# A two-layer graph kernel: two passes in one block, an earlier softmax chain, wider sums

### Which function is being tuned?

```python
q, k, vv = heads(x * SCALE), heads(x2), heads(v)
scores = jnp.where(adj > 0, einsum('hnd,hmd->hnm', q, k), -9e15)
x = layernorm(x + einsum('hnm,hmd->hnd', softmax(scores, -1), vv))
h = (x @ W_w.T + W_b).reshape(N, H, D)
s_src, s_dst = einsum('bhd,d->bh', h, a[:D]), einsum('bhd,d->bh', h, a[D:])
e = leaky_relu(s_src[:, None, :] + s_dst[None, :, :], 0.2)
e = jnp.where(adj[:, :, None] == 0, -1e9, e)
h2 = einsum('ijh,jhd->ihd', softmax(e, 1), h)
x = layernorm(x + elu(h2))
```

### What was edited?

Both passes stand in one block. SyncE, ScalarE and VectorE read the flag inside the first pass, ahead of their last stages; TensorE and GpSimd read it where they did. In the second layer the stages from the scores to the turned-back weights of a group rank before the previous group's products and divisions. In the first layer two neighbouring batches of products are summed over the head columns by one instruction where the first of them has two chunks.

```diff
 def edge_stages(layer, g):
     n, rank = layer * NG + g, 100 * layer + g
+    early = rank - (1.3 if layer else 0.3)
...
-        put("DVE", 0.65, rank, ("score", 1, g), ...)
+        put("DVE", 0.65, early, ("score", 1, g), ...)
...
-    put("PE", 0.7, rank - 0.3, ("turn", layer, g), ...)
-    put("DVE", 2.2 if g == BIG_GROUP else 1.5, rank - 0.3, ("scan", layer, g), ...)
-    put("ACT", 0.35, rank - 0.3, ("exp", layer, g), ...)
-    put("PE", 0.5, rank - 0.3, ("back", layer, g), ("exp", layer, g))
+    put("PE", 0.7, early, ("turn", layer, g), ...)
+    put("DVE", 2.2 if g == BIG_GROUP else 1.5, early, ("scan", layer, g), ...)
+    put("ACT", 0.35, early, ("exp", layer, g), ...)
+    put("PE", 0.5, early, ("back", layer, g), ("exp", layer, g))

 def general_pass(...):
-        block = ctx.enter_context(nc.Block())
...
-            with sp.If(sp.value_load(needed, min_val=0, max_val=1) > 0):
+            with sp.If(seen["sp"] > 0):
...  (the same for act and dve)

 def edge_pass(...):
-        block = ctx.enter_context(nc.Block())
...
                 elif stage[0] == "out":
+                    if k == NT - 1:
+                        seen["sp"] = sp.value_load(needed, min_val=0, max_val=1)
...  (act ahead of the last "emit", dve ahead of the last "refine")
-                        for i, (c0, m) in some:
-                            dve.wait_ge(s("queries_read"), plan.batch0[0, g] + i + 1)
-                            ins = v.tensor_reduce(score[:, n % 2, 1 + c0:1 + c0 + m, :]..., by_head(prod[:, i % 2, 0:m * C]), AX_X, ALU.add)
-                            ...
+                        i, (c0, m) = some[-1]
+                        dve.wait_ge(s("queries_read"), plan.batch0[0, g] + i + 1)
+                        if len(some) == 2 and some[0][1][1] == 2:
+                            c0, m, products = some[0][1][0], m + 2, prod[:].rearrange("p i c -> p (i c)")[:, 0:(m + 2) * C]
+                        else:
+                            products = prod[:, i % 2, 0:m * C]
+                            if len(some) == 2:
+                                st.did(v.tensor_reduce(score[...], by_head(prod[:, 0, 0:C]), AX_X, ALU.add))
+                        ins = v.tensor_reduce(score[:, n % 2, 1 + c0:1 + c0 + m, :]..., by_head(products), AX_X, ALU.add)

 def resnorm_gnn(...):
+            with nc.Block() as block:
+                seen = edge_pass(nc, block, ...)
+                general_pass(nc, block, ..., seen)
```

More of the change, by code:

```diff
@@ L327, in edge_stages @@
         else:
-            put("DVE", 0.65, rank, ("score", 1, g), ("copy_src", g), ("gather", 1, (plan.q0[g] + plan.C[g] - 1) | 1), ("turn",) + divmod(n - 2, NG))
+            put("DVE", 0.65, early, ("score", 1, g), ("copy_src", g), ("gather", 1, (plan.q0[g] + plan.C[g] - 1) | 1), ("turn",) + divmod(n - 2, NG))
             scores = ("score", 1, g)
@@ L334, in edge_stages @@
         one_before = bank_before(plan, n)
-        put("PE", 0.7, rank - 0.3, ("turn", layer, g), scores, one_before and ("weigh",) + where[one_before - 1], listed(NQ - 1) if n == NG - 1 else None)
-        put("DVE", 2.2 if g == BIG_GROUP else 1.5, rank - 0.3, ("scan", layer, g), ("turn", layer, g), last_pens("copy_pens", g), ("exp",) + divmod(n - 1, NG) if n else None)
-        put("ACT", 0.35, rank - 0.3, ("exp", layer, g), ("scan", layer, g), ("back",) + divmod(n - 1, NG) if n else None)
-        put("PE", 0.5, rank - 0.3, ("back", layer, g), ("exp", layer, g))
+        put("PE", 0.7, early, ("turn", layer, g), scores, one_before and ("weigh",) + where[one_before - 1], listed(NQ - 1) if n == NG - 1 else None)
+        put("DVE", 2.2 if g == BIG_GROUP else 1.5, early, ("scan", layer, g), ("turn", layer, g), last_pens("copy_pens", g), ("exp",) + divmod(n - 1, NG) if n else None)
+        put("ACT", 0.35, early, ("exp", layer, g), ("scan", layer, g), ("back",) + divmod(n - 1, NG) if n else None)
+        put("PE", 0.5, early, ("back", layer, g), ("exp", layer, g))
         for i, (c0, m) in enumerate(plan.batches[layer, g]):
@@ L426, in bank_before, with general_pass @@
     return plan.batch0[divmod(same[-1] + 1, len(GROUPS))] if same else 0
-def general_pass(nc, x, xT, adj, kT, v, wT, w_b, a, out, sdT_dram, needed, out_stored):
+def general_pass(nc, block, x, xT, adj, kT, v, wT, w_b, a, out, sdT_dram, needed, out_stored, seen):
     N, C = x.shape
@@ L602, in _ @@
         def _(act):
-            with act.If(act.value_load(needed, min_val=0, max_val=1) > 0):
+            with act.If(seen["act"] > 0):
                 for stored in out_stored:
@@ L645, in _ @@
         def _(dve):
-            with dve.If(dve.value_load(needed, min_val=0, max_val=1) > 0):
+            with dve.If(seen["dve"] > 0):
                 for stored in out_stored:
@@ L728, in _, with edge_pass @@
                     last.then_inc(norm_ready, 1)
-def edge_pass(nc, x, adj, kv, w_nat, wT, w_b, a, out, table, needed, out_stored):
+def edge_pass(nc, block, x, adj, kv, w_nat, wT, w_b, a, out, table, needed, out_stored):
+    seen = {}
     N, C = x.shape
@@ L1264, in _ @@
                     k = stage[1]
+                    if k == NT - 1:
+                        seen["act"] = act.value_load(needed, min_val=0, max_val=1)
                     act.wait_ge(s("refined"), k // 2 + 1)
@@ L1626, in _ @@
                                             ring[:, at:at + m, 0:C], ALU.mult).then_inc(s("queries_read"), 1)
-                        for i, (c0, m) in some:
-                            dve.wait_ge(s("queries_read"), plan.batch0[0, g] + i + 1)
[L1629 to L1633, removed]
+                        i, (c0, m) = some[-1]
[5 more added lines that the diff above has]
+                            if len(some) == 2:
+                                st.did(v.tensor_reduce(score[:, n % 2, 1 + some[0][1][0]:1 + c0, :].rearrange("p c h -> p (c h)"), by_head(prod[:, 0, 0:C]), AX_X, ALU.add))
+                        ins = v.tensor_reduce(score[:, n % 2, 1 + c0:1 + c0 + m, :].rearrange("p c h -> p (c h)"), by_head(products), AX_X, ALU.add)
+                        if i == len(plan.batches[0, g]) - 1:
+                            ins.then_inc(s("scores_ready"), 1)
+                        else:
+                            st.did(ins)
                     else:
@@ L1716, in _ @@
                     two = slice(j % 2 * 2, j % 2 * 2 + 2)
+                    if j == NT // 2 - 1:
+                        seen["dve"] = dve.value_load(needed, min_val=0, max_val=1)
                     dve.wait_ge(s("guess_ready"), j + 1)
@@ L1735, in _ @@
                     st.wait()
-                    v.tensor_scalar(needed, bad_sum[:], 0.0, None, ALU.is_gt)
+                    st.did(v.tensor_scalar(needed, bad_sum[:], 0.0, None, ALU.is_gt))
+                    st.wait()
+    return seen
 N_BELOW = 2
@@ L1746, in resnorm_gnn @@
         with nc.semaphore("out_stored_even") as even, nc.semaphore("out_stored_odd") as odd:
-            edge_pass(nc, x, adj, kv, w_nat, wT, w_b, a, out, table, needed[:], [even, odd])
-            general_pass(nc, x, xT, adj, kT, v, wT, w_b, a, out, sdT_dram, needed[:], [even, odd])
+            with nc.Block() as block:
+                seen = edge_pass(nc, block, x, adj, kv, w_nat, wT, w_b, a, out, table, needed[:], [even, odd])
+                general_pass(nc, block, x, xT, adj, kT, v, wT, w_b, a, out, sdT_dram, needed[:], [even, odd], seen)
 def kernel(x, adj, L0_gnn_x2, L0_gnn_v, L1_gnn_W_w, L1_gnn_W_b, L1_gnn_a):
```

### What did one profiled run look like?

One profiled execution on the slowest core, in us unless ns is written; L12 is line 12 of the kernel. 1 busy time (PEld: TensorE's weight loads), 2 busy tenths in 40 slices (PEclk: granted clock), 3 DMA queues, 4 the chain that ended last, 5 costly groups with the idle time before them and its releaser, 6 DMA issues. The chain is left out here.

```text
span 398.9 us, 5506 instructions
## 1 busy us (share of the span) xinstructions
PE 239.3 (60%) x1394; PEld 170.6 (43%) x1394; DVE 304.9 (76%) x884; ACT 165.3 (41%) x473; POOL 214.7 (54%) x327
## 2 busy tenths in 40 slices
PE   0315868663766567746984979770332970768750
PEld 0214645342544445534763747540221750545530
DVE  2997899989999989999899858588414493686771
ACT  5432446642067326653453243530020076275452
POOL 7264565555741676681257851117777777776000
PEclk9999979776596669986997789986585797597885
DMA  7969566662783594570027350003444455445101
GB/s 298 391 143 287 209 219 183 215 248 73 207 264 119 195 312 124 160 217 10 17 64 207 91 149 34 30 28 96 111 111 110 110 137 133 138 116 149 40 28 32
DMA packets 24516, 57.93 MB, mean 145 GB/s; under 512 B 6592, under 2 KB 14912, under 8 KB 22432
## 3 DMA queue, kind: packets, MB, share of 16 engines
q0 software_dynamic: 10032, 31.77, 28.7%
q1 hardware_dynamic: 14448, 25.77, 18.4%
HBM read 53.20 MB, written 4.33 MB: 144 GB/s over the span
## 5 line engine op out<-in xcount | busy, mean ns | idle before, releaser
L1048 POOL DMA_INDIRECT e_ring<-in_kv,e_col_i x78 | 78.6, 1007 | 40.8 <-issue 22.7
L1048 POOL DMA_INDIRECT e_ring<-table,e_col_i x78 | 74.9, 961 | 26.1 <-issue 23.6
L1420 PE MATMUL e_po<-e_weighted,e_sel_edges 128*128 128x264 f32 x158 | 46.3, 445 | 8.7 <-DVE e_weighted L1688 8.6
L1496 DVE MAX8 e_raw<-e_search 128x8 bf16<-128x256 bf16 (+1 forms) x88 | 41.6, 514 | 1.2
L1420 PEld LDWEIGHTS e_po<-e_weighted,e_sel_edges 128*128 128x128 f32 x158 | 33.6, 221 | 17.7 <-DVE e_weighted L1688 11.2
L1366 PE MATMUL e_pq<-e_left,e_sel_rows 128*128 128x256 bf16 x156 | 38.0, 341 | 0.0
L1141 ACT ACTIVATE e_search<-e_search 128x2048 bf16<-128x2048 int32 x16 | 30.6, 1912 | 14.2 <-DVE e_raw L1496 7.1
L1688 DVE TENSOR_TENSOR e_weighted<-e_ring,e_pc 128x528 f32<-128x528 f32 (+1 forms) x42 | 26.8, 677 | 3.6 <-PE e_pc L1394 2.2
L1420 PE MATMUL e_po<-e_left,e_search 128*128 128x264 f32 x84 | 27.8, 492 | 2.5 <-DVE e_left L1688 2.5
L1625 DVE TENSOR_TENSOR e_prod<-e_pq,e_ring 128x512 f32<-128x512 f32 (+1 forms) x40 | 25.4, 670 | 4.5 <-PE e_pq L1366 3.3
L1366 PE MATMUL e_pq<-e_xres,e_sel_rows 128*128 128x256 bf16 x78 | 26.7, 342 | 0.3 <-DVE e_prod L1625 0.2
(11 more groups left out here) (221 smaller groups left out, 605.6 us busy)
## 6 DMA issues: line engine op xcount, KB each, us to landing
e_search<-in_adj SPq DMA_DIRECT2D x16, 1024.0 KB, 6.0
table<-e_hx SPq DMA_DIRECT2D x16, 136.0 KB, 1.8
e_ring<-in_kv SPq DMA_DIRECT2D x1, 2112.0 KB, 13.3
out<-e_prod SPq DMA_DIRECT2D x16, 128.0 KB, 2.1
e_ring<-in_kv,e_col_i POOLq DMA_INDIRECT x78, 3.9
e_ring<-table,e_col_i POOLq DMA_INDIRECT x78, 2.9
e_xres<-in_x SPq DMA_DIRECT2D x2, 512.0 KB, 7.2
e_xres<-in_x SPq DMA_DIRECT2D x3, 256.0 KB, 9.0
```

The lines of the kernel that those rows point to most:

```text
L1048: nc.gpsimd.indirect_dma_start(out=rings[layer][:, q % RING[layer], :], out_offset=None, in_=kv if layer == 0 else table, in_offset=bass.I ...
L1420: last = nc.tensor.matmul(po[n % 2][:, 0:CV], selection(layer, q, 1)[:, 0, :], weighted[plan.weighed_into(b)][:, j * CV:(j + 1) * CV], sta ...
L1496: last = v.max(raw[:, i * TOP:(i + 1) * TOP], segs[:, i])
```

### How fast was the old version?

| what | value |
|---|---|
| time, median of 3 runs | 401.18 us (400.74 to 403.07) |
| the profiled execution | 400.63 us, its span 398.9 us |
| VectorE (DVE) busy | 304.9 us, 76% of the span |
| TensorE (PE) busy | 239.3 us, 60% |
| GpSimd (POOL) busy | 214.7 us, 54% |
| ScalarE (ACT) busy | 165.3 us, 41% |
| one store of the output, issue to landing | 2.1 us (median) |
| last instruction counted as busy (ScalarE) ends at | 392.86 us |

### Faster or slower?

New time over old: 0.9877, so faster.

The changed kernel takes 397.6 us (median of 4 runs, 395.43 to 398.9) against 402.09 us of the kernel before (4 runs, 400.74 to 403.07): 0.9877 of it, 95% interval 0.984 to 0.9913, about 4.9 us (the two medians differ by 4.5 us).

A forecast was written before the change was run, and what follows sets the result against it. GpSimd's 78 row gathers were taken to set the second layer's pace, with the tail the larger part to gain. Gains of 4.8 (tail), 1.7 (end) and 1 us (first layer) summed to 7.5 us: 393.7 us, range 390.0 to 398.0.

The forecast's parts named there:

- 4.8, nothing and 1.7 us: Second layer's tail: summing starts 4.8 us earlier, stretch behind it unchanged at 6.9 us, end of the span 1.7 us shorter.
- 1 us in the first layer: First layer, VectorE: 40 sums become about 20, some 2.5 us less work, counted as 1 us gained.
- near 377.5 us: Tail, TensorE: last group's summing starts at 377.5, not 382.28, after finishing the previous group; 4.8 us gained.
- the gathers 1.3 us earlier: Second layer, GpSimd: ranking the weights' chain ahead removes a 1.3 us wait, so the gathers come 1.3 us earlier.
- the 3.5 us assumed: Tail: delay from a last gather's start to landed data, 3.5 us in the 88-row group, applied to the last group.
- The rival forecast: Second layer: VectorE waits for late gathers, 2 us a group over three groups, 401 to 404 us; no separate chance given.
- the 6.9 us behind the summing unchanged: Tail, behind the last group's summing on TensorE: this stretch was claimed to stay at 6.9 us.
- The long wait of GpSimd: Second layer: GpSimd stopped once, 1.3 us, before a gather needing an earlier group's weights; the new order should remove it.
- 1.7 us off for the second block and the late reads: End of the span: of 6.0 us behind ScalarE's last instruction, the last store takes 2.1; 1.7 us of the rest goes.
- a fixed 0.14 us out of each narrow sum: First layer, VectorE: each sum of 0.674 us (0.409 for half the columns) has about 0.14 us fixed cost.

### Why was the prediction right in direction and too large?

The forecast was 393.7 us, 7.5 us gained; the change gained about 4.9 us, and the time lay inside the range. **The gain comes from two parts of the change.** The new order of the second layer alone brought the time to 0.9893 of the kernel before, and shortened the stretch from the last gather to ScalarE's last instruction from 25.34 to 21.49 us. One block with early flag reads alone brought 0.993, and shortened the end of the span, behind ScalarE's last instruction, from 6.04 to 2.68 us. Both intervals leave out 1, and the two figures multiply to 0.982; both parts together brought 0.9811, and 0.9773 with ScalarE's flag read moved. The third part, the wider sums, gave no gain that a run shows: alone they measured 1.0014 (0.9979 to 1.0048), and the whole change stood at 0.9877 and 0.9861, above both kernels without them.

In the two profiles the span went from 398.9 to 394.1 us. Up to the end of the last summing 4.75 us were gained (386.78 to 382.03), from there to ScalarE's last instruction 2.06 us were lost, and behind it 2.11 us were gained. The forecast had 4.8, nothing and 1.7 us there, and 1 us in the first layer, which did not come.

**The order: near about when the last group is summed, partly by luck, and wrong about what follows it.** The prediction had the last group's summing on TensorE start near 377.5 us and not at 382.28, because the previous group had to be finished there first. At 377.70 TensorE began a run of six matmuls, but the first two are the previous group's; the last group's own follow VectorE's product of 377.56, with weights loaded from 378.31 on (`e_pl` holds the weights of the previous group, `e_pc` those of the last):

```profile
377.22 0.42 DVE L1699 TENSOR_TENSOR e_left<-e_ring,e_pl 128x264 f32<-128x264 f32 x1
...
377.56 0.69 DVE L1699 TENSOR_TENSOR e_left<-e_ring,e_pc 128x528 f32<-128x528 f32 x1
...
378.31 0.74 PEld L1425 LDWEIGHTS e_po<-e_left,e_sel_edges 128*128 128x128 f32 x4 [0.32 <-DVE e_left L1699]
```

What led there was not what the prediction had counted. It had the gathers 1.3 us earlier, but the last one started 0.80 us later; its rows could be used 4.34 us after that start, for the 3.5 us assumed; and TensorE, through with all but that last piece of the previous group at 376.31, stood idle for 0.67 us before 377.70, waiting for VectorE. The rival forecast, a loss because VectorE waits for a late gather while ready products queue behind it, shows once in these lines, 1.08 us before 372.66; over the second layer VectorE's waits for gathered rows came to 20.1 us for 23.3 before.

The prediction then took "the 6.9 us behind the summing unchanged". That step failed: from the end of the summing to ScalarE's last instruction there were 6.08 us before (386.78 to 392.86, so 6.9 was a misreading) and 8.14 us after. Three runs divide the difference: with the new order alone this stretch took 7.64 us, with one block and its early flag reads alone 6.42 us, with both and the narrow sums 7.97 us. So the order costs about 1.6 us here and ScalarE's flag read 0.34 us. Moving the softmax chain ahead pushed the previous pair of tiles' norm and output stages back, into the last pair's chain. Before, ScalarE had finished the previous pair's output at 385.24, ahead of the last pair's first division at 386.02; in the changed kernel it ran that output in the middle of the last pair's chain. The timelines of the kernel before and of the changed one (the end of the residual sum on VectorE, then ScalarE's next step on it):

```profile
388.50 0.08 DVE L1457 DVE_READ_ACCUMULATOR e_y<-e_y,e_xres 128x1 f32 x1
...
388.68 0.20 ACT L1224 ACTIVATE e_norms<-e_norms 128x1 f32<-128x1 f32 x1
```

```profile
384.51 1.09 ACT L1273 ACTIVATE e_prod<-e_y,e_shift,e_rstd 128x256 f32<-128x256 f32 x2
384.53 0.08 DVE L1462 DVE_READ_ACCUMULATOR e_y<-e_y,e_xres 128x1 f32 x1
...
385.51 0.19 ACT L1227 ACTIVATE e_norms<-e_norms 128x1 f32<-128x1 f32 x1
```

ScalarE took up the sum 0.10 us after it was there (388.58 to 388.68) before, and 0.90 us after it (384.61 to 385.51) now. A step earlier it was the same: the first exponential of the last pair began 0.83 us after its division had ended (381.91 to 382.74), behind the previous pair's norm steps, where it was 0.04 us before. ScalarE's read of the flag, between the last two output stages, is another 0.34 us (they start 0.83 us apart in place of 0.49). With that read moved to where ScalarE waits, the two ran in 1.09 us again. The first of the two stages also waited for an earlier store (0.97 us of idle time, for 0.82 before), which is the small rest.

**A gain that the prediction did not have: TensorE's clock.** The windows of the kernel before and then of the changed one, around the last summing (length of the stretch, busy us and instructions of TensorE's matmuls, its weight loads, VectorE, ScalarE and GpSimd; granted clock, DMA share, GB/s):

```profile
380.02:382.52 2.50, 0.50 (x2) 0.38 (x3) 2.40 (x7) 1.55 (x6) 0.00 (x0) 0.91 0.01 3
382.52:385.02 2.50, 2.50 (x6) 1.94 (x7) 1.49 (x6) 1.28 (x4) 0.00 (x0) 0.50 0.00 0
```

```profile
375.82:378.32 2.50, 1.80 (x9) 0.88 (x7) 2.34 (x7) 1.56 (x6) 0.00 (x0) 1.00 0.00 0
378.32:380.82 2.50, 2.50 (x11) 1.71 (x11) 2.23 (x5) 0.83 (x2) 0.00 (x0) 1.00 0.00 0
```

Before, TensorE stood nearly idle (0.50 of 2.5 us, half of that the summing's own first matmul) until VectorE's weighted rows came, and then summed at 0.50, the level of 1.2 GHz, until 385.02 at least: 12 matmuls in 4.50 us. In the changed kernel it was busy for 1.80 us of the 2.5 around the start of the summing and ran at 1.00, 2.4 GHz: 14 matmuls, two of them the previous group's, in 1.77 + 2.05 us. At the second pace the 12 would take 3.3 us, so by this estimate the clock is worth about 1.2 us of TensorE's work. Some 0.8 us of it reached the chain: the last group's own matmuls took 3.72 us from their weight load to their end (378.31 to 382.03), since VectorE put a division of the previous pair (378.52) between their products. The late start of the summing and this gain offset each other, and it ended at 382.03, where the prediction's 377.5 and the old 4.50 us also lead; that is luck. The clock also differs between executions of one kernel: a second profile of the changed kernel had 0.50 for 5 us earlier in the tail, and a tail of 24.14 us.

**The long wait of GpSimd: small.** The prediction counted 1.3 us for a wait before one gather. The wait went, but the gathers' stretch shortened only from 98.4 to 97.9 us (97.4 to 97.7 in the other kernels with the new order), and a run with the old order had no such wait and took 98.1 us. It was worth 0.3 to 1 us.

**The end: the term was too small.** The prediction counted 1.7 us off for the second block and the late reads. With one block and the early reads alone the end fell by 3.4 us: in the kernel before no data moved in the last 3 us, only two packets of instructions, the last of six behind the stores, while with one block the last store was landing until 0.9 us before the end, and one packet followed. How much of this is the block and how much the late reads no run tells. In the changed kernel the end fell by 2.1 us only: in both profiles of it (ends of 3.93 and 3.67 us) two packets of instructions follow one after the other once the last store has landed, about 2 us before the end of the span. The three profiles with one block and the narrow sums have ends of 2.68, 2.69 and 3.01 us. Why the wider sums should bring a packet more is not shown; that they shift where the code is cut into fetched pieces is a guess. The Trainium skill's page "Runtime: NRT & Kernel Launch", section "Instruction fetch mechanics", says that a branch to code outside the fetched pages waits for a fetch by DMA; the instruction packets at the end of these traces are consistent with it, but no run here took a branch away alone.

**The wider sums: no gain, and by the timeline a small loss.** The prediction took a fixed 0.14 us out of each narrow sum (0.674 us for 512 columns, 0.409 for 256) and counted 1 us gained. With the wider sums alone that gain lies just outside the interval. But two narrow sums behind each other overlap, and the first of them need not wait for the second product. VectorE's timeline, before and after, for the same pair of batches:

```profile
124.48 1.28 DVE L1625 TENSOR_TENSOR e_prod<-e_pq,e_ring 128x512 f32<-128x512 f32 x2
125.68 1.27 DVE L1629 TENSOR_REDUCE e_score<-e_prod 128x16 f32<-128x512 f32 x2
126.87 0.87 DVE L1555 TENSOR_SCALAR e_sel_rows<-e_search,e_half 128x512 bf16<-128x512 f32 x2
```

```profile
125.01 1.28 DVE L1630 TENSOR_TENSOR e_prod<-e_pq,e_ring 128x512 f32<-128x512 f32 x2
126.33 1.22 DVE L1640 TENSOR_REDUCE e_score<-e_prod 128x32 f32<-128x1024 f32 x1
127.46 0.88 DVE L1560 TENSOR_SCALAR e_sel_rows<-e_search,e_half 128x512 bf16<-128x512 f32 x2
```

Two narrow sums take 1.27 us together, the wide one 1.22. But they begin 1.20 us after the first product began, while the second product is still in flight, and the wide one begins 1.32 us after it. From the first product to the next instruction it is 2.39 us before and 2.45 us after. Over 18 such pairs that is about 1.1 us more, an estimate, on an engine that is busy 92 to 94% of the time from 60 to 220 us. What it costs in the time is not settled: the wider sums alone measured 0.6 us longer (0.8 shorter to 1.9 longer), and on one chip the whole change took 396.96 us where the change without them, and with the flag read moved, took 393.83. The read is 0.34 us of that and the longer end 0.7 to 0.9; the rest, about 2 us, is more than the first layer's 1.1 us; runs of one kernel differ by about 3 us, and no run settles it.

### What carries over to other kernels?

When a chain is ranked ahead, ask what it pushes back and whether that lands in the last chain: here 5.5 us gained up to the end of the summing, measured from the last gather (19.3 to 13.7 us), became 3.5 us, mostly because the previous pair's norm and output stages fell into the end. A flag that an engine must read belongs where the engine waits anyway: ScalarE's read cost nothing there, and 0.34 us between two stages of the last chain. Before two instructions are joined, look at the start-to-start times in the timeline and not at their durations: where they overlap there is no fixed cost to save, and the joined one may have to wait for more.

### What was not expected of the hardware?

The boundary between two blocks, with the flag reads behind it, was dear: with one block and the early reads the time from ScalarE's last instruction to the end of the span was 3.4 us shorter, in a kernel that skips the second pass altogether. And the granted clock of TensorE in the tail went with the order of the work: in the kernel before and in the ones that kept its order, the last group's summing began at 0.50 behind a nearly idle stretch, and in all profiles with the new order at 1.00.
